# Order of the first loads, of the second prologue and of the swapped mask in a four-layer diffusion transformer kernel

**Trace summary.** One profiled execution on the slowest core, in us unless ns is written; L12 is line 12 of the kernel. 1 busy time (PEld: TensorE's weight loads), 2 busy tenths in 40 slices (PEclk: granted clock), 3 DMA queues, 4 the chain that ended last, 5 costly groups with the idle time before them and its releaser, 6 DMA issues.

```text
span 1774.6 us, 26479 instructions
## 1 busy us (share of the span) xinstructions
PE 1469.2 (83%) x9534; PEld 616.8 (35%) x9534; DVE 1165.3 (66%) x3998; ACT 810.1 (46%) x1018; POOL 409.7 (23%) x525
## 2 busy tenths in 40 slices
PE   4877899898877687877788896989989899899976
PEld 3112233233535454444333232323233333323343
DVE  5977777544348676797688765867676675664141
ACT  0043446564236364343564552645544454456613
POOL 2001111112125646144145110131211212101020
PEclk9568899899989797686887896998989899899988
DMA  6202020000000002001001102020010202000000
GB/s 224 56 3 56 1 56 1 3 1 1 10 1 30 1 2 54 1 1 54 3 1 46 44 2 61 1 56 1 23 34 1 56 1 55 2 1 9 7 7 6
DMA packets 23529, 43.23 MB, mean 24 GB/s; under 512 B 5915, under 2 KB 16219, under 8 KB 23016
## 3 DMA queue, kind: packets, MB, share of 16 engines
q1 hardware_dynamic: 22824, 36.43, 7.5%
q10 hardware_dynamic: 576, 5.11, 0.7%
HBM read 30.44 MB, written 11.08 MB: 23 GB/s over the span
## 4 chain that ended last, share of the span: by engine, by line
PE 46%; DVE 26%; ACT 8%; DMA 6%; issue 5%; SPq 5%; POOL 4%; another core or an unknown queue 0%; DVEq 0%; ACTq 0%; POOLq 0%
PE ps L868 7%; DVE mx L1677 7%; PE ps L848 4%; PE ps L1046 3%; SPq L579 3%; PE ps L1033 3%; PE ps L756 3%; PE ps L957 3%; PE ps L856 3%; ACT ptc L1220 3%; PE ps L915 2%; DVE cmx L1699 2%; DVE ps L1674 2%; ACT pt L1121 2%; PE ps L882 2%
## 5 line engine op out<-in xcount | busy, mean ns | idle before, releaser
L1121 ACT ACTIVATE pt<-ps 128x1024 f32<-128x1024 f32 x384 | 384.9, 1022 | 418.6 <-PE ps L848 256.9
L1677 DVE TENSOR_REDUCE mx<-ps 128x1 f32<-128x512 f32 x512 | 322.8, 681 | 109.8 <-PE ps L756 109.2
L756 PE MATMUL ps<-kstack,qstack 48*128 48x512 bf16 x768 | 230.6, 443 | 58.7 <-DVE mx L1677 31.1
L1674 DVE CUSTOM_DVE_ANT_0 ps<-ps,smask 128x512 f32<-128x512 f32 x256 | 171.4, 713 | 84.0 <-PE ps L756 83.7
L868 PE MATMUL ps<-pt,vs 128*18 128x512 f32 x1536 | 218.1, 642 | 2.1 <-ACT pt L1121 2.1
L848 PE MATMUL ps<-qstack,kstack 51*128 51x512 bf16 x768 | 170.5, 418 | 53.6 <-DMA qstack<-m_parts 32.5
L756 PEld LDWEIGHTS ps<-kstack,qstack 48*128 48x128 bf16 x768 | 52.4, 96 | 279.5 <-issue 120.4
L1699 DVE TENSOR_REDUCE cmx<-ps 128x8 f32<-128x616 f32 x96 | 76.2, 796 | 81.9 <-PE ps L915 40.9
L957 PE MATMUL ps<-e,kwide 64*77 64x512 f32 x384 | 94.9, 609 | 3.7 <-ACT ptc L1220 2.5
L848 PEld LDWEIGHTS ps<-qstack,kstack 51*128 51x128 bf16 x768 | 38.1, 95 | 167.3 <-issue 50.5
L1033 PE MATMUL ps<-gact,w 128*128 128x512 f32 x160 | 85.3, 660 | 10.0 <-DVE wmx L1699 3.5
(11 more groups left out here) (255 smaller groups left out, 2461.6 us busy)
## 6 DMA issues: line engine op xcount, KB each, us to landing
qk_parts<-split SPq DMA_DIRECT2D x72, 128.0 KB, 2.4
qstack<-qk_parts SPq DMA_DIRECT2D x48, 96.0 KB
kstack<-qk_parts SPq DMA_DIRECT2D x48, 96.0 KB
qstack<-qk_parts SPq DMA_DIRECT2D x48, 64.0 KB
kstack<-qk_parts SPq DMA_DIRECT2D x48, 64.0 KB
w<-in_w ACTq DMA_DIRECT2D x1, 1856.0 KB, 10.3
w<-in_w ACTq DMA_DIRECT2D x1, 1728.0 KB, 14.1
qstack<-qk_parts SPq DMA_DIRECT2D x48, 32.0 KB
```

What stands on the lines that cost most here:

```text
L756: pe.matmul(take(*key)[:, :], qstack[r:r + STACK_Q, j * N + t * P:j * N + (t + 1) * P], kstack[r:r + STACK_Q, j * N:(j + 1) * N], start=Tr ...
L1121: act.activation(pt[:, o_p:o_p + 2 * N], bank_of(*key)[:, :], ACT.Exp, scale=SCALE)\
L1674: dve.tensor_tensor_reduce(bank[:, :], bank[:, :], smask[:, t * N:(t + 1) * N], 1.0, TAKEN, ALU.add, ALU.max, m1).then_inc(*emptied(*key))
L1677: dve.tensor_reduce(m1, bank[:, :], AX_X, ALU.max).then_inc(*emptied(*key))
```

**Starting point.**

| what | value |
|---|---|
| median of 3 runs | 1774.54 us (1767.7 to 1778.45) |
| profiled execution, its own time | 1776.37 us |
| span of the profiled execution | 1774.6 us |
| granted TensorE clock, mean | 0.867 of full speed |
| busy: TensorE matmul | 1469.2 us (83%) |
| busy: VectorE | 1165.3 us (66%) |
| busy: ScalarE | 810.1 us (46%) |
| busy: GpSimd | 409.7 us (23%) |
| chain that ended last | PE 46%, DVE 26%, ACT 8%, DMA 6%, issue 5%, SyncE's queue 5%, POOL 4% |

**Computes.**

```python
# layer 0, cut
shift_a, scale_a, gate_a, shift_m, scale_m, gate_m = split(silu(c) @ W_mod + b_mod, 6)
q, k, v = split(modulate(ln(x), shift_a, scale_a) @ W_qkv + b_qkv, 3)      # 16 heads of 8
x = x + gate_a * (softmax(q k^T * scale) v @ W_proj + b_proj)
x = x + softmax(q_c k_c^T * scale) v_c @ W_cproj + b_cproj                 # k_c, v_c from ln(context)
x = x + gate_m * (gelu(modulate(ln(x), shift_m, scale_m) @ W_mlp1 + b_mlp1) @ W_mlp2 + b_mlp2)
# layer 3, cut
s = where(attn_mask, q k^T * scale, finfo.min); a = softmax(s)
```

**Patch.** Five edits:

- SyncE issues `x` of batch 0, `condT`, `ident` and `cols`, waits until these and the first weights have landed, and only then issues the other loads.
- ScalarE issues the first weights, waits, computes Silu, and only then issues the remaining weights of layers 1, 3 and 0 (Silu was behind these issues).
- The load of `rows` (768 KB, bias and gate rows of two layers, broadcast to all partitions) leaves the first loads and is issued behind the stacks of (0, 0); every gate now waits on `rows_in`.
- The second prologue runs ahead of everything in body 1, and H of (0, 1) goes from in front of Y of (0, 0) to places 0.05 to 0.6 within it.
- The swapped mask is asked for ahead of the stacks and maxima rows of its body instead of behind them.

```diff
     if lb == SEQ[1]:
-        return spread(n, -0.2, 0.0)
+        return spread(n - 1, 0.05, 0.45) + [0.6]
     return spread(n - 1, 0.45, 0.85) + [0.9]
...
-        for n, s in enumerate(order):
-            if i == 1 and order[n - 1:n + 1] == ["H", "Y"]:
-                second_prologue()
+        if i == 1:
+            second_prologue()
+        for s in order:
             next(at[s])
...
                 sp.dma_start(dst, src).then_inc(loaded_first, 16)
+            sp.wait_ge(loaded_first, 16 * N_FIRST)
+            sp.wait_ge(loaded_x, 16)
             for dst, src in ((ctok[:, :], a["ctok"]), (x[:, N:B * N], a["x"][:, N:B * N]),
...
-                             (cmrow_u[:, :], a["cmask_u"].rearrange("b k -> (b k)").partition_broadcast(P)),
-                             (rows[:, :], a["rows"][0:2 * ROWS * C].partition_broadcast(P))):
+                             (cmrow_u[:, :], a["cmask_u"].rearrange("b k -> (b k)").partition_broadcast(P))):
                 sp.dma_start(dst, src).then_inc(loaded, 16)
...
+            def first_rows():
+                sp.dma_start(rows[:, :], a["rows"][0:2 * ROWS * C].partition_broadcast(P)).then_inc(rows_in, 16)
...
+                if body.get("R") == (2, 0):
+                    swapped_mask()
                 if "H" in body and body["H"][0] in FULL:
                     parts_to_dram(*body["H"])
                     load_stacks(*body["H"])
+                if body.get("H") == SEQ[0]:
+                    first_rows()
                 if "Y" in body and body["Y"][0] in FULL:
                     m_rows(*body["Y"])
-                if body.get("R") == (2, 0):
-                    swapped_mask()
...
             act.dma_start(w[:, 0:first], a["w"][:, 0:first]).then_inc(loaded_first, 16)
+            act.wait_ge(loaded_first, 16 * N_FIRST)
+            act.activation(scondT[:, :], condT[:, :], ACT.Silu).then_inc(silu_done, 1)
             for l in (1, 3, 0):
                 at, lo = W_AT[l]["mod"], W_SRC[l]["mod"]
                 n, done = sum(WIDTHS[l].values()), first if l == 0 else 0
                 act.dma_start(w[:, at + done:at + n], a["w"][:, lo + done:lo + n]).then_inc(loaded_w[l], 16)
-            act.wait_ge(loaded_first, 16 * N_FIRST)
-            act.activation(scondT[:, :], condT[:, :], ACT.Silu).then_inc(silu_done, 1)
...
-                if l >= 2:
-                    dve.wait_ge(rows_in, 16 * (l - 1))
+                dve.wait_ge(rows_in, 16 * max(l, 1))
...
-N_LOADS = 9
+N_LOADS = 8
```

**Effect.** The edit saved 0.57% of the run time.

| | kernel before | changed kernel |
|---|---|---|
| median | 1773.78 us (10 runs, 1766.74 to 1778.45) | 1762.92 us (10 runs, 1756.5 to 1768.82) |
| ratio | | 0.9943, 95% interval 0.9925 to 0.9961 |
| span of the profiled execution | 1774.6 us | 1767.0 us |
| granted clock, mean | 0.867 | 0.864 |
| busy: TensorE, VectorE | 1469.2, 1165.3 us | 1475.8, 1165.9 us |

The change makes the kernel 10.9 us faster by the medians, which is 0.6%, and 7 to 13 us by the interval of the ratio. The forecast was 1757 us, in a range of 1747 to 1769.

The account below looks back on a forecast made before the run. The prediction took a wait for a load to end last at both changed places, the start and the swapped mask. It summed 8 + 7.7 + 2 to about 18 us saved, forecasting 1757 us, range 1747 to 1769.

Parts of the forecast that it names:

- The first loads, 7 us: Kernel start: with the first loads alone, VectorE's 6.90 us idle goes; H(0, 0) ends at about 21 instead of 28.35 us.
- the delayed loads: Second prologue: loads issued later hold it back a little, so the first maxima come at 39 us instead of 37.
- H of (0, 1), charged with 9 us within the maxima: First maxima: H(0, 1) moves in unhidden, costing 9 us, between its busy VectorE work and the 12.0 us it took alone.
- The start nets 8 us: Whole start: first maxima 17 us sooner, less 9 us for H(0, 1) within them, leaves a gain of 8 us.
- The mask, 7.7 us, nearly all on the path: Middle: asked for ahead of the stacks, the swapped mask is there; VectorE's 7.70 us wait goes, nearly all on the path.
- 2 us for less low clock after the shorter stand: After the mask's gate: a shorter stand of TensorE may spare some of the low clock behind it, 2 us.
- The way to the other side: H(0, 1) costs 12 us or more, late loads cancel the start's gain, lower clocks outweigh the mask's: 1778 us; no own chance.

**Why the prediction came near, and which terms were off.**

The forecast was a gain of about 18 us, to 1757 us; the gain was 10.9 us, to 1762.92 us, within the range, and the terms of the sum were less right than that.

The main cause of the outcome: the kernel became 10.9 us faster (ratio 0.9943, 0.9925 to 0.9961), and most of it is the swapped mask, asked for ahead of the stacks instead of behind them. Its transfer was issued at 1084.07 us before and at 1024.00 after. That removes 7.8 us of stand of TensorE at 1080 us (11.59 to 3.80 us), and with that edit alone the kernel took 1763.02 us against 1773.33 (ratio 0.9946, 0.9922 to 0.9970). With the edits of the start alone it took 1768.96 against 1773.33: 4.4 us by the medians, 2.0 by the ratio of 0.9989, and the interval (0.9964 to 1.0013) does not exclude zero; the traces before and after the whole change show 5.3 us at the first exponentials of the first pair (104.68 to 99.35 us). The sum of the two trace readings, 13.1 us, lies within the intervals of both sets of runs: 10.9 us by the medians (7 to 13) and 14.7 (10 to 20).

- **The first loads, 7 us.** The prediction let VectorE's 6.90 us of idle time before the first modulation go. Right: 19.99 to 13.01 us. `cols`, issued at 2.10 us in both kernels, landed 14.71 us later before and 4.68 after, when the loads behind it on its own queue and on ScalarE's were held back. The Trainium skill, "DMA: Bandwidth & Descriptors", section "Queues, rings and completion order", says that a DMA engine goes round between the queues that have work, packet by packet. By that, a small load beside another queue's megabytes is slowed though it stands early in its own queue; the 14.71 against 4.68 us fit it, but both queues were held back together, and no run here tells their shares apart.
- **What holding back the other loads costs.** The prediction let the maxima start at 39 instead of 37 us, for "the delayed loads". The term was too small by 1 us: they started at 40.00, as VectorE stood idle 3.22 us ahead of the second prologue (the modulations of two layers, context norm and constants), for the last of the held-back loads. With the two waits for the first loads taken out and all else as changed, the first modulation came 6.0 us later but the first exponentials only 2.9. So about half of what the first loads win was handed back within 12 us.
- **H of (0, 1), charged with 9 us within the maxima.** H of a pair is its norm, its projections and their split; this one moved from in front of the maxima of the first pair to within them. The direction was right, the term too small. The first maxima came 16.0 us sooner and the first exponentials 5.3, so the stretch between took 10.7 us more. Charging the elapsed 12.0 us that H took alone, with 7.3 us of busy time on VectorE, would have been nearer than 9: VectorE and TensorE were both full at a clock of 0.50, two projections stood in the chain with 2.06 us, and little was hidden. With the old order put back the first maxima came 12.0 us later, the first exponentials 1.1 us later, and the median, 1761.58, was not higher. The new order gained nothing that whole runs show.
- **The start nets 8 us.** This step failed: it was 5.3 at the first exponentials, 1.0 lost by the held-back loads and 1.7 by H. Whether the 5.3 us last to the end is not shown for this change: at 1022 us a kernel with the old start stood at 1022.34, the changed kernel at 1023.28 and 1021.04 in its two traces.
- **The mask, 7.7 us, nearly all on the path.** Right at the step, 7.8: in all six traces with the edit the stand was 3.80 us. Further on it is less sure. From the last residual ahead of the step to the next one behind it, two kernels with the late mask took 80.6 and 78.7 us, and the six traces 71.9 to 75.3, which is 3.4 to 8.7 us less.
- **2 us for less low clock after the shorter stand.** Wrong, 0 at best. After the stand of 11.59 us the next two stretches of 10 us had a clock of 0.50 and 0.64, after the one of 3.80 us 0.50 and 0.66. With the edits of the start alone, a stand of 11.47 us was followed by 0.53 and 1.00, and the next residual came 1.6 to 2.5 us sooner after it than in the six traces with the short stand. So the short stand did not spare low clock in any trace, and the length of the stand alone did not set it. Behind all eight stands the clock began at its lower level, 1.2 GHz.
- **The way to the other side, clocks that take the gain back.** It did not come as a loss, but the granted clock shows as scatter. Two executions of the same instructions were 0.4 us apart at 104 us, 6.7 at the second residual (270.79 and 264.08) and 6.2 at 1028, with granted clocks of 0.61 and 0.78 from 100 to 120 us and of 0.86 and 0.97 from 185 to 235. In the traces of before and after, the two savings sum to 13.1 us and the spans differ by 7.6. A second trace of the changed kernel was 8.1 us shorter than the first at a clock of 0.878 instead of 0.864. The Trainium skill, "TensorE: Matmul & The Clock Gate", section "What's actually happening", calls "run-variable" how many matmuls of one kernel run at the lower clock before it rises; the traces agree in kind, with the 0.61 and 0.78 in the same stretch of like executions. Whether a saving at the start stays was tried with a larger one: with half of the first maxima left out, the first exponentials came 11.6 us sooner, the end of the profiled execution 8.7 and the median 20.1. That large saving is not given back beyond the scatter; why the median shows more than the traces is open.

**What to carry to other kernels.**

A transfer that waits for nothing near its own place in the program should not stand behind others in the issuing engine's order: look for a consumer idle on a DMA, then for what stands in front of that DMA's issue. Moving work out of the front of a stage into a stretch where two engines are both full gained about 1 us of 12 here; charge it with the elapsed time that it took alone. Giving first loads the queues to themselves wins on the first consumer and must be followed to the next one: subtract the new wait there. And a gain of half a per cent is not read from the spans of two traces of a kernel whose TensorE clock switches; read it at the step, and compare landmarks close behind it.

**What the runs showed of the hardware.**

- In the changed kernel TensorE shows 18.61 of 20 us busy from 60 to 80 us, in the kernel before 19.91, and the granted clock is 0.50 in both; the scores there are 48-row matmuls (L756 before, L762 after) whose results VectorE reads one by one. A high busy share in the profile did not bring the clock up.
- The low clock behind a stand of TensorE differs between like stands. Full speed was back some 17 us after a stand of 11.59 us ended, some 10 us after one of 11.47 us, and some 15 to 17 us after six of 3.80 us, with the same work behind all of them.
- Executions of the same work drift apart, and the granted clock differs where they do: the same residual came at 1028.49 and at 1022.34 us, with clocks of 0.86 and 0.97 from 185 to 235 us.
